# A fused graph-convolution and state-space stage with its per-step work in another order and its small operations on other engines

### Which function is being tuned?

```python
h = relu(adj @ x @ gcn_w + gcn_b)                  # 4096 nodes, 128 features
h = (h - mu) * rsqrt(var + EPS) * ln_g + ln_b
xz = h @ w_in                                      # 128 -> 2 x 256: xc and z
xconv = sum(xpad[k:k + L] * conv_w[:, k] for k in range(4)) + conv_b
u = silu(xconv)
dbc = u @ w_xp                                     # 256 -> 8 + 16 + 16
dt = softplus(dbc[:, :8] @ w_dt + b_dt)
B, C = dbc[:, 8:24], dbc[:, 24:]                   # 16 states
dA, dBu = exp(dt[:, :, None] * A), dt[:, :, None] * B[:, None, :] * u[:, :, None]
h_t = dA_t * h_{t-1} + dBu_t ;  y_t = h_t @ C_t     # scan over the nodes
y = (ys + u * D_skip) * silu(z)
x = layernorm(x + y @ w_out)
```

### Which lines change?

The order within a step changes. The time step (`times`, `keep_dt`, `logs`) now comes ahead of the split of B and C. In each unit PE issues `spread(m + 1)` before `add(m - LAG)`. The remainders of the split are formed by PE in `work` (identity and minus-identity products) in place of two subtractions on VectorE; the three-part bf16 bias is added by one product in place of four f32 ones. The small layer-norm operations (variance plus EPS, the offset) go from VectorE to GpSimd. Many pieces move to another unit, the gate's Silu to the step's last unit (with the first half of z held in `sz` until then); ScalarE's table with exp and ln is loaded explicitly. PAIRED, the units whose states GpSimd adds to the unit before, goes from four to three, so that PE sums 13 tiles a step, not 12.

```diff
-    PAIRED = (1, 3, 5, 11)
+    PAIRED = (3, 9, 11)
...
 # gpsimd
+            def rstd_of(var, var_count, rstd, nb, root, count, offset):
+                pool.wait_ge(var, var_count)
+                pool.tensor_scalar(rstd[:, :, 0], mv[:, :, 1], EPS, None, ALU.add).then_inc(root, 1)
+                pool.tensor_scalar(nb[:, :], mv[:, :, 0], -1.0, None, ALU.mult)
+                pool.wait_ge(root, 2 * count - 1)
+                pool.tensor_tensor(rstd[:, :, 1], rstd[:, :, 0], half[:, 0:BLOCKS], ALU.pow).then_inc(root, 1)
+                pool.wait_ge(root, 2 * count)
+                pool.tensor_tensor(nb[:, :], nb[:, :], rstd[:, :, 1], ALU.mult).then_inc(offset, 1)
...
-                if n == 4 and c > 0:
+                if n == 8 and c > 0:
                     x_power(c - 1)
                 if k < STEPS:
-                    if n == 2:
+                    if n == 1:
                         h_power(k)
-                    if 7 <= n < 7 + TAPS - 1:
-                        add_tap(k, n - 7)
-                    if n == 14:
+                    if 5 <= n < 5 + TAPS - 1:
+                        add_tap(k, n - 5)
+                    if n == 12:
                         inputs(k)
...
 # tensor
+            def split_rest(k):
+                pe.wait_ge(dt_taken, D * (k + 1))
+                pe.matmul(work[0:DT0, :], ident[0:DT0, 0:DT0], dbc[0:DT0, :], start=True, stop=False)
+                pe.wait_ge(bc_part, PARTS * k + 1)
+                pe.matmul(work[0:DT0, :], minus[0][:, :], bc[k % 2][:, :], start=False, stop=True).then_inc(rest_done, 1)
+            def split_low(k):
+                pe.wait_ge(bc_part, PARTS * k + 2)
+                pe.matmul(work[0:DT0, :], minus[1][:, :], bc[k % 2][:, :], start=False, stop=True,
+                          skip_group_check=True).then_inc(rest_done, 1)
...
+                if m + 1 < UNITS:
+                    spread(m + 1)
                 if m >= LAG:
                     add(m - LAG)
-                if m + 1 < UNITS:
-                    spread(m + 1)
+                if n == 2:
+                    skip(c)
                 if c + 2 < STEPS:
                     gather(c + 2, n, False)
...
+                    if n == 0:
+                        hidden(k)
+                    if n == 3:
+                        turn(k)
+                    if n in (4, 5):
+                        project_x(k, n - 4)
+                if n == 6 and c > 0:
                     output(c - 1, k if k < STEPS else None)
...
+                    if n == 9:
                         low_rank(k)
+                    if n in (10, 11):
+                        times(k, n - 10)
+                    if n == 12:
+                        split_rest(k)
+                    if n == 13:
+                        split_low(k)
+                if n in (14, 15):
+                    project_z(c, n - 14)
...
 # scalar
+                if n == 0 and k < STEPS:
+                    keep_ax(k)
...
+                    if n == 8:
+                        keep_u(k)
+                    if n == 9:
+                        keep_rows(k)
+                if n == 9 and c > 0:
                     normalize_x(c - 1)
...
+                if n == 14:
+                    keep_z(c)
+                if n == 15:
+                    gate(c)
...
 # vector
-                    if n == 3:
-                        residual(c - 1)
-                    if n == 4:
-                        moments_x(c - 1)
-                    if n == 5:
-                        offset_x(c - 1)
...
+                if n == 1:
+                    if k < STEPS:
+                        moments_h(k)
+                    if c > 0:
                         readout(c - 1)
+                if n == 7 and c > 0:
+                    residual(c - 1)
+                    moments_x(c - 1)
```

More of the change, by code:

```diff
@@ L860, in mamba_stage @@
     UNITS = STEPS * STATE
-    PAIRED = (1, 3, 5, 11)
+    PAIRED = (3, 9, 11)
     DT0 = PARTS * ROWS
+    EXP_LN = "natural_log_exp_and_others"
     adj_u8 = kept["adj"][:, :].rearrange("p (t n) -> p t n", t=TILES)
@@ L877, in mamba_stage @@
         w_rows = a.sb("w_rows", [P, D * P], F32)
-        w_dt, gcn_b, ones = w_rows[DT0:DT0 + RANK, :], w_rows[0:1, 0:P], w_rows[0:1, P:2 * P]
+        w_dt, bias_in = w_rows[DT0:DT0 + RANK, :], w_rows[0:DT0, 0:P]
+        bias = a.sb("bias", [DT0, P], BF16)
+        minus = [a.sb(f"minus{k}", [DT0, DT0], BF16) for k in range(PARTS - 1)]
         cvec = a.sb("cvec", [P, 2 + D * (TAPS + 3)], F32)
@@ L892, in mamba_stage @@
         ax = a.sb("ax", [P, CHUNK], F32)
-        bc_rest = ax
-        h = a.sb("h", [P, BLOCKS, FEAT], F32)
-        dbc = h[:, :, :].rearrange("p b f -> p (b f)")
+        h = ax[:, :].rearrange("p (b f) -> p b f", b=BLOCKS)
+        dbc = ax
         hT = [a.sb(f"hT{k}", [P, CHUNK], F32) for k in range(2)]
@@ L931, in mamba_stage @@
         h_root = a.sem("h_root")
-        h_nb_ready = a.sem("h_nb_ready")
+        h_offset = a.sem("h_offset")
         h_norm = a.sem("h_norm")
@@ L944, in mamba_stage @@
         dbc_ready = a.sem("dbc_ready")
[L945 to L948, removed]
+        bc_part = a.sem("bc_part")
+        rest_done = a.sem("rest_done")
+        minus_zero = a.sem("minus_zero")
         C_stored = a.sem("C_stored")
@@ L969, in mamba_stage @@
         x_root = a.sem("x_root")
-        x_nb_ready = a.sem("x_nb_ready")
+        x_offset = a.sem("x_offset")
+        z_kept = a.sem("z_kept")
+        paired = a.sem("paired")
         xt_loaded = a.sem("xt_loaded")
@@ L1042, in _ @@
                     load_x(c - 1)
-                if n == 12 and c + 1 < STEPS:
+                if n == 9 and c + 1 < STEPS:
                     store_C(c + 1)
@@ L1046, in _ @@
                     load_C(m + CRING)
-                if n == 6 and c > 0:
+                if n == 10 and c > 0:
                     store_x(c - 1)
@@ L1055, in _ @@
             pool.memset(half[:, :], -0.5).then_inc(consts, 1)
-            pool.memset(ones, 1.0).then_inc(consts, 1)
+            pool.memset(minus[0][:, 0:ROWS], 0.0).then_inc(minus_zero, 1)
+            pool.memset(minus[1][:, 0:2 * ROWS], 0.0).then_inc(minus_zero, 1)
             pool.memset(xc[:, :, CHUNK:], 0.0).then_inc(consts, 1)
             pool.memset(state[:, :, :], 0.0).then_inc(consts, 1)
-            pool.wait_ge(consts, 4)
+            pool.wait_ge(consts, 3)
             pool.wait_ge(deg1, 1)
@@ L1068, in _ @@
                 pool.wait_ge(picking, 2 + k)
+            def rstd_of(var, var_count, rstd, nb, root, count, offset):
[6 more added lines that the diff above has]
+                pool.tensor_tensor(nb[:, :], nb[:, :], rstd[:, :, 1], ALU.mult).then_inc(offset, 1)
             def h_power(k):
-                pool.wait_ge(h_var, k + 1)
-                pool.tensor_tensor(h_rstd[:, :, 1], h_rstd[:, :, 0], half[:, 0:BLOCKS], ALU.pow).then_inc(h_root, 1)
+                rstd_of(h_var, k + 1, h_rstd, h_nb, h_root, k + 1, h_offset)
             def x_power(c):
-                pool.wait_ge(x_var, c + 1)
-                pool.tensor_tensor(x_rstd[:, :, 1], x_rstd[:, :, 0], half[:, 0:BLOCKS], ALU.pow).then_inc(x_root, 1)
+                rstd_of(x_var, c + 1, x_rstd, x_nb, x_root, c + 1, x_offset)
             def add_tap(k, j):
@@ L1131, in hidden @@
                 pe.wait_ge(ax_ready, k + 1)
+                if k >= 2:
+                    pe.wait_ge(sz_ready, k - 1)
                 if k > 0:
-                    pe.wait_ge(dt_taken, D * k)
+                    pe.wait_ge(bc_part, PARTS * k)
+                pe.matmul(work[:, :], pick[:, 0:1].broadcast_to([DT0, P]),
+                          bias[:, :].unsqueeze(1).broadcast_to([DT0, BLOCKS, P]), start=True, stop=False)
                 for b in range(BLOCKS):
-                    pe.matmul(work[:, b * P:(b + 1) * P], ax[:, b * P:(b + 1) * P], gcn_w[:, :],
-                              start=True, stop=False)
-                    mm = pe.matmul(work[:, b * P:(b + 1) * P], ones, gcn_b, start=False, stop=True)
+                    mm = pe.matmul(work[:, b * P:(b + 1) * P], ax[:, b * P:(b + 1) * P], gcn_w[:, :],
+                                   start=False, stop=(b == BLOCKS - 1))
                 mm.then_inc(h_done, 1)
@@ L1143, in output @@
                 if before is not None:
-                    pe.wait_ge(h_relu, before + 1)
+                    pe.wait_ge(xc_ready, D * (before + 1))
                 else:
-                    pe.wait_ge(sz_ready, D * (c + 1))
+                    pe.wait_ge(sz_ready, c + 1)
                 for b in range(BLOCKS):
@@ L1172, in project_z @@
                     if c + 1 < STEPS:
-                        pe.wait_ge(xc_ready, D * (c + 2))
+                        pe.wait_ge(bc_part, PARTS * (c + 2))
                     else:
@@ L1181, in low_rank @@
             def low_rank(k):
-                pe.wait_ge(u_ready, D * (k + 1))
-                if k > 0:
-                    pe.wait_ge(sz_ready, D * k)
```

(158 more changed lines are left out.)

31 lines of the change are left out of this document (6 added, 25 removed).

### What did one profiled run look like?

How to read it: one execution, slowest core, us unless ns; L and a number is a source line. 1 busy time by engine, 2 the same in 40 slices (tenths; PEclk the granted TensorE clock), 3 DMA queues, 4 the chain that set the end, 5 groups by cost and what they waited for, 6 DMA issues and landing times. The chain is left out here.

```text
span 1757.9 us, 25569 instructions
## 1 busy us (share of the span) xinstructions
PE 1390.5 (79%) x8484; PEld 924.8 (53%) x8484; DVE 1169.4 (67%) x2164; ACT 1002.0 (57%) x1797; POOL 558.9 (32%) x296
## 2 busy tenths in 40 slices
PE   5798898748777777776877656996699997699996
PEld 5687787313323333333332223553478886578885
DVE  3864676228787878787887953232867676768786
ACT  1876685246464646474747321000688884788874
POOL 1011000248686767676777740111000000000000
PEclk9899999868898888888878688998799999799998
DMA  8999600201221212121212216553111010221221
GB/s 113 112 115 115 76 25 18 69 23 56 54 62 49 60 54 60 49 61 54 61 54 60 66 48 176 161 161 101 38 30 30 24 30 19 62 53 35 54 54 31
DMA packets 153475, 113.08 MB, mean 64 GB/s; under 512 B 8057, under 2 KB 131906, under 8 KB 153154
## 3 DMA queue, kind: packets, MB, share of 16 engines
q1 hardware_dynamic: 118498, 89.25, 18.2%
q0 software_dynamic: 34864, 23.07, 12.6%
q10 hardware_dynamic: 48, 0.02, 0.0%
HBM read 135.08 MB, written 10.78 MB: 83 GB/s over the span
## 5 line engine op out<-in xcount | busy, mean ns | idle before, releaser
L1099 POOL TENSOR_TENSOR mamba_X<-mamba_X,mamba_C 128x1024 f32<-128x1024 f32 x128 | 301.1, 2352 | 181.0 <-ACT mamba_state L1426 180.9
L1546 DVE TENSOR_TENSOR_SCAN mamba_X<-mamba_dA,mamba_state,mamba_X 128x512 f32<-128x512 f32 x256 | 314.1, 1268 | 5.1 <-ACT mamba_dA L1397 2.4
L1219 PE MATMUL mamba_y<-mamba_X,kept_ident 128*128 128x512 f32 x384 | 241.0, 761 | 46.9 <-POOL mamba_X L1102 23.3
L1397 ACT ACTIVATE mamba_dA<-mamba_dt,mamba_A 128x512 f32<-128x512 f32 x256 | 169.7, 681 | 156.0 <-DVE mamba_X L1546 122.0
L439 PE MATMUL gat_bank<-gat_G,gat_m 128*128 128x259 f16 x2048 | 234.2, 278 | 29.3 <-issue 11.3
L439 PE MATMUL spread_bank<-spread_G,spread_m 128*128 128x260 f16 x2048 | 231.9, 276 | 29.8 <-DVE spread_m L641 26.1
L439 PE MATMUL mix_bank<-mix_G,mix_m 128*128 128x256 f16 x2048 | 229.4, 276 | 29.6 <-DVE mix_m L641 25.9
L439 PEld LDWEIGHTS gat_bank<-gat_G,gat_m 128*128 128x128 fp8e4 x2048 | 201.2, 99 | 62.2 <-issue 31.3
L439 PEld LDWEIGHTS mix_bank<-mix_G,mix_m 128*128 128x128 fp8e4 x2048 | 202.2, 99 | 56.8 <-issue 30.9
L439 PEld LDWEIGHTS spread_bank<-spread_G,spread_m 128*128 128x128 fp8e4 x2048 | 199.2, 97 | 62.5 <-issue 31.4
L1507 DVE TENSOR_TENSOR mamba_X<-mamba_du,mamba_B 128x1024 f32<-128x1024 f32 x128 | 153.5, 1199 | 105.9 <-PE mamba_B L1205 54.1
(11 more groups left out here) (277 smaller groups left out, 1724.7 us busy)
## 6 DMA issues: line engine op xcount, KB each, us to landing
mamba_C<-scratch_dt SPq DMA_DIRECT2D x128, 256.0 KB, 3.2
gcn_stage<-kept_adj SPq DMA_DIRECT2D x64, 256.0 KB, 2.7
kept_adj<-in_adjT POOLq DMA_DIRECT2D x7, 2048.0 KB, 43.1
spread_xt<-scratch_x SPq DMA_DIRECT2D x12, 256.0 KB, 3.9
mix_xt<-scratch_feat SPq DMA_DIRECT2D x12, 256.0 KB, 4.5
kept_adj<-in_xT SPq DMA_DIRECT2D x2, 1024.0 KB, 8.0
kept_adj<-in_adjT POOLq DMA_DIRECT2D x4, 512.0 KB, 10.6
gat_xt<-in_x SPq DMA_DIRECT2D x8, 256.0 KB, 6.7
```

The lines of the kernel that those rows point to most:

```text
L1099: pool.tensor_tensor(x, x, per_tile(C[m % CRING][:, :]), ALU.mult).then_inc(hC_ready, 1)
L1219: mm = pe.matmul(ps_y[:, d, :], ident[:, :], X[m % XRING][:, d, :], start=(n == (1 if 1 in PAIRED else 0)), stop=(n == STATE - 1))
L1397: act.activation(dA[:, i % ARING, :], dt[c % 2][:, d, :], ACT.Exp, scale=A[:, d, n:n + 1])\
L1546: dve.tensor_tensor_scan(x[:, d, :], dA[:, i % ARING, :], x[:, d, :], state[:, n, d:d + 1], ALU.mult, ALU.add).then_inc(scanned, 1)
```

### What were the times without the change?

| what | value |
|---|---|
| span of the profiled execution | 1757.9 us |
| its own time | 1759.47 us |
| granted TensorE clock, mean | 0.888 |
| busy shares of the whole span | PE 79%, DVE 67%, ACT 57%, POOL 32% |
| fused stage | about 365 to 895 us; a step of 16 units repeats every 85 us |
| DVE scan (L1546), 128x512 | 256 of 1268 ns |
| DVE drive (L1507), 128x1024 | 128 of 1199 ns |
| POOL product with C (L1099), 128x1024 | 128 of 2352 ns |
| PE add (L1219), 128x512 pieces | 384 of 761 ns |
| ACT decay (L1397), 128x512 | 256 of 681 ns |

### Faster or slower?

Faster: a run takes 5.4% less time than it did.

The changed kernel takes 1662.95 us (median of 4 runs, 1662.29 to 1663.61), against 1758.61 us for the kernel before on the same chip: a ratio of 0.9457 (95% interval 0.944 to 0.9473), 95.7 us less. The span of its profiled execution is 1661.1 us, that execution's own time 1662.62 us.

A forecast was written before the change was run, and what follows sets the result against it. The prediction took VectorE to bound the fused stage: 7.5 us of operations plus about 7 of waits, 14 us for each of seven steps and a few in the last, about 103 us less, giving 1656 us (1622 to 1698).

The forecast's parts named there:

- VectorE sets the pace, so what leaves its list is won: Fused stage: VectorE, busy 69.6 of 86 us a step, sets the pace; operations taken off it save about 7.5 us.
- its 7.5: VectorE's step: four small kinds of operation leave, 6.1 us, and two shorter ones besides, about 7.5 us in all.
- All of that lies on the path, for VectorE hardly waits elsewhere: VectorE's step in the fused stage: the whole 7.5 us of operations taken off it shortens the step.
- two thirds of 14 us a step: VectorE's waits, some 14 us a step: two thirds go with the broadcast first and inputs earlier; others stay or turn new.
- The inputs' wait of 5.4 us: VectorE's waits: 5.4 us of some 14 a step are for inputs that GpSimd makes at unit 14, now at unit 12.
- a risk of the gate: ScalarE's gate with two table loads in unit 15: named among waits that stay or turn into new ones, no size given.
- about 16 us of VectorE's step: VectorE's step beside scans and drives of 59.8 us: small operations and waits, about 16 us.
- a stall of 22 us a step: Slower case, chance 0.04: GpSimd's norm chain and ScalarE's gate stall in-order engines over 22 us a step, ending at 1775 us.
- GpSimd as the next bound: Fused stage: GpSimd's step stays at 60 to 64 us, so a step under 65 us is out of reach.

### Why was the prediction right, and which steps of it were not?

The forecast was 1656 us (1622 to 1698) against a measured 1662.95 us: the sum came out, 95.7 us gained where 103 were forecast. The mechanism was right in the main, a shorter list and shorter waits on VectorE, but two steps on the way were wrong and one price was missing, so that the sum comes this close is partly luck.

**Main cause.** VectorE, the busiest engine of the stage, got through a step in 71.73 us in place of 85.31: 7.7 us less of its own busy time and 5.7 us less of waiting. This took two things at once, and neither gives the whole gain alone. With only the norm's small operations on GpSimd and the broadcast of B ahead of the sums, put into the old order of the pieces, the kernel took 1735.62 us, 22.7 us less than before. With the new order and those two undone, it took 1716.46 us, 41.1 us less. Together they give 95.7 us, so 95.7 - 22.7 - 41.1 = 32 us come only from having both. What is called the new order here also holds the tables, three pairs in place of four, and the split and the bias on TensorE. Undone alone in the changed kernel, the earlier place of the inputs was worth 10.4 us and the split on TensorE nothing; which of the other pieces carries the rest of the 41.1 us stays open.

**"VectorE sets the pace, so what leaves its list is won": right for the norm, wrong for the split.** Putting the norm's four operations back cost 24.4 us, 3.3 us a step, for the 3.5 us that they took there. Putting the split's two subtractions back on VectorE cost nothing: 1663.6 us. They added 3.1 us of busy time a step and took 3.3 us of waits away, for they stand late in the step, where VectorE waits anyway: 2.63 us for a broadcast of B became 0.84, and 0.95 and 1.71 us at the end of the step became 0.73. The prediction counted the split as won (2.1 us of its 7.5).

**"All of that lies on the path, for VectorE hardly waits elsewhere": this step failed.** It summed the parts as if each paid in any order, and next to 14 us of waits a step. In the old order the two parts took 4.7 us of busy time off VectorE and it waited longer, 17 us a step in place of 15.7: 5.3 for the split, 3.9 in one wait for the decays, 5.4 for the inputs. By the trace, the next step's preparation ran late in the step as a second chain nearly as long as VectorE's list. In the new order the two parts nearly add: together they are worth 54.6 us, one at a time 24.4 and 35.4.

**Waits: the prediction had two thirds of 14 us a step go and new ones come, and counted about 7 in its sum.** Measured, they fell from 15.7 to 10.0 us, by 5.7: the right way and somewhat less. The wait for the broadcast fell from 7.7 to 3.6; with the sums put ahead of it again it was 13.1, and the kernel lost 35.4 us. The inputs' wait of 5.4 us is gone, but their move to unit 12 is worth only 10.4 us by itself. The new waits, 6.4 us for the decays, are partly those that the prediction named: 1.71 us of them stand behind the gate's Silu and the table load after it, at the end of the step.

**The tables were not priced.** The prediction named ScalarE's table loads only as a risk of the gate. Without the explicit load the kernel lost 24.0 us: two more loads of 1.28 us stood in the time step's logarithm, ahead of the decays of the running step. The Trainium skill ("ScalarE: Activation LUTs", section "Table sets: the hidden batching unit") says that one set, natural_log_exp_and_others, has both exp and ln, and that a kernel should batch by set; this case agrees where the kernel loads that set by name: four loads a step, and none between exp and ln, against six without the explicit load. The kernel before had four as well, so this is a loss that the new order avoids and not a part of the gain by itself.

**Two figures of the prediction do not follow from its rows.** It gives the small operations and waits together as about 16 us of VectorE's step; by its own numbers they are 86 - 59.8 = 26 us, and 16 are the idle time alone. The sum does not use it. And a stall of 22 us a step against a gain of 14 would end near 1759.5 + 7 x 8 = 1816 us, not at 1775.

**GpSimd as the next bound: not reached.** Forecast 60 to 64 us of work a step, measured 59.26 of 71.73. TensorE's granted clock, a mean over the step between its levels of 1.2 and 2.4 GHz, rose from 0.84 to 0.93 of full speed while its busy time fell from 64.18 to 60.33 us a step. That is not the main cause: with the norm's operations on VectorE and the sums first again, in the new order, it was 0.93 too, in a step of 78.37 us. What share of that run's 41.1 us the clock has was not separated.

### What carries over to other kernels?

When several engines run in-order lists of nearly the same length, price a part of a change twice: what it takes off the busiest engine, and which wait or chain that engine will meet sooner. Work that stands just ahead of a wait can cost nothing, as the split did here. Undo one part at a time in the new kernel, and put it alone into the old one, before crediting it. On an in-order engine, issue first the short product that another engine waits for, ahead of the long one that itself waits. Before moving small work, look at whether its duration is its own.

### What did the runs show of the hardware?

A 128x4 operation of VectorE with two inputs in SBUF (the offset) takes 0.16 us alone and up to 1.72 us while GpSimd works through a 2.35 us instruction on SBUF: in the kernel before, one ended at 579.02 + 1.72 = 580.74 us, GpSimd's product at 580.72. It happened again when the operations were put back, at 618.90 + 1.71 = 620.61 us on VectorE against 618.25 + 2.35 = 620.60 on GpSimd:

```profile
618.25 2.35 POOL L1105 TENSOR_TENSOR mamba_X<-mamba_X,mamba_C 128x1024 f32<-128x1024 f32 x1 [2.77 <-ACT mamba_state L1462]
618.90 1.71 DVE L1532 SCALAR_TENSOR_TENSOR mamba_h_nb<-mamba_mv,mamba_h_rstd 128x4 f32<-128x4 f32 x1
```

The addition of EPS, 128x4 with one tensor as input, does the same: 0.17 us in the start of the kernel before, and 563.62 + 1.37 = 564.99 us against 562.61 + 2.36 = 564.97 on GpSimd in its steps. The scans (one input in PSUM) keep their 1.27 us beside GpSimd. The Trainium skill ("SBUF — State Buffer", section "Who interferes with whom") says that a VectorE instruction with two SBUF inputs contends with a GpSimd instruction that reads SBUF, and in its section "Summary: rules for kernel authors" that the second of them to issue fully blocks until the first finishes; the lines of the offset above agree.

A subtraction of 96x512 with one input in PSUM took 0.69 us in the kernel before; with both in SBUF it took 1.21 us on average beside a busy GpSimd. The subtraction of 32x512, with both inputs in SBUF, took 0.68 us in the start of the kernel before, with GpSimd idle, and 2.42 us in its steps.
